# Masking the odd attention tiles with two 32-row products in separate row groups

## The diff under test

In odd tiles each of the two mask products takes 32 rows where it took 128. `tiledh` is a matrix of 128 x 128 whose entry is 1 where row and column agree modulo 32, that is, four identities of 32 side by side in each group of 32 rows. The product for bank 0 uses rows 0 to 31 of `tiledh` and of version 1 of the mask, the one for bank 1 rows 64 to 95 of both; every 32 rows of version 1 are alike. Even tiles stay as they were. The matrix comes as one more load of 64 KB at the start of the six layers, and VectorE turns it into bf16 once.

```diff
@@ -175,6 +175,7 @@
         ropel = sb("ropel", [P, 2, TPB, 2 * DH], scope=late)
         wmask = sb("wmask", [P, 2, GW], BF16, scope=late)
         identh = sb("identh", [P, P], BF16, scope=late)
+        tiledh = sb("tiledh", [P, P], BF16, scope=late)
         kT = sb("kT", [P, 2, PAIRS, HALO + P], scope=late)
         Vp = sb("Vp", [P, NWIN, PAIRS, DH], scope=late)
         tiny = sb("tiny", [P, 2], scope=late)
@@ -286,7 +287,8 @@
             (bg1[:, :], a["bg1"]), (low[:, :, :], a["low"]),
         ]
         wmask32 = m1
-        late_loads = [(rope[:, :, :, :], a["rope"]), (wmask32[:, :, 0:GW], a["wmask"])]
+        tiled32 = m1[:, 0, GW:GW + P]
+        late_loads = [(rope[:, :, :, :], a["rope"]), (wmask32[:, :, 0:GW], a["wmask"]), (tiled32, a["tiled"])]
 
         def load_projection(sp, l, kind, done):
 
@@ -1044,8 +1046,13 @@
             pe.wait_ge(t_qTc, n + 2)
             pe.wait_ge(t_kTc, n + 2)
             for j in range(2):
-                pe.matmul(PS[:, BS + j, :], identh[:, :], wmask[:, ds(first, 1), :], start=True, stop=False,
-                          skip_group_check=True)
+                if half == 1:
+                    r = slice(DH * j, DH * j + WIN)
+                    pe.matmul(PS[:, BS + j, :], tiledh[r, :], wmask[r, 1, :], start=True, stop=False,
+                              skip_group_check=True)
+                else:
+                    pe.matmul(PS[:, BS + j, :], identh[:, :], wmask[:, ds(first, 1), :], start=True, stop=False,
+                              skip_group_check=True)
             for p in range(PAIRS):
                 for w in range(NWIN):
                     for hd in range(2):
@@ -1820,6 +1827,7 @@
             end_phase(dve, PH_ZERO)
             dve.wait_ge(s_load2, 16 * len(late_loads))
             dve.tensor_copy(identh[:, :], ident[:, :])
+            dve.tensor_copy(tiledh[:, :], tiled32)
             dve.tensor_copy(wmask[:, :, :], wmask32[:, :, 0:GW]).then_inc(s_cast, 1)
             dve.wait_ge(s_cast, 1)
             rope_dve(dve, 0)
@@ -1879,6 +1887,7 @@
     first = seen & ~((rows[:, None] < WIN) & (j < WIN))
     m = np.stack([first, seen], 1)
     k["wmask"] = np.where(np.tile(m, (1, 1, GW // KEYS)), 0.0, NEG).astype(f)
+    k["tiled"] = (rows[:, None] % WIN == rows[None, :] % WIN).astype(f)
     return k
 
 
```

## The computation

```python
def local_attention(q, k, v):          # 16 heads of 64, windows of w = 32 queries
    ...
    bk2, bv2 = (look(bk), look(bv))    # keys of the window before and of this one: 64
    mask = (it < jb) | (it > jb + w) | (jb == -1)
    sim = jnp.einsum('bhwie,bhwje->bhwij', bq, bk2) * QK_SCALE
    sim = jnp.where(mask, -jnp.finfo(sim.dtype).max, sim)
    attn = jax.nn.softmax(sim, -1)
    out = jnp.einsum('bhwij,bhwje->bhwie', attn, bv2)
    ...

for i in range(DEPTH):                 # DEPTH = 6
    x = attn_layer(shift_tokens(x), Wqkv[i], q_scale[i], k_scale[i], Wo[i]) + x
    x = ffn_layer(shift_tokens(x), ln_g[i], ln_b[i], W1[i], b1[i], W2[i], b2[i]) + x
```

## The kernel as it stood

| | |
|---|---|
| median of three runs | 4039.33 us |
| the profiled execution | 4038.72 us, span 4036.9 us |
| granted TensorE clock, mean of the span | 0.989 of full speed |
| TensorE products (PE) busy | 3826.9 us, 95% |
| TensorE weight loads (PEld) busy | 2767.2 us, 69% |
| VectorE (DVE) busy | 3094.2 us, 77% |
| ScalarE (ACT) busy | 2558.3 us, 63% |
| GpSimd (POOL) busy | 2078.3 us, 51% |
| chain that ended last | PE 87%, DVE 4%, issue 3%, ACT 2% |
| of it the line of the mask (L1047) | 2% |
| of it the line of the scores (L1054) | 6% |

### Its profile

The page is one execution under the profiler, slowest core; times in us unless marked ns, Lnnn a source line. Parts: engine busy times, 40 slices in busy tenths (PEclk is TensorE's granted clock), DMA queues, the critical chain, the costliest instruction groups (busy, mean ns, idle before and its releaser), DMA issues.

```text
span 4036.9 us, 163488 instructions
## 1 busy us (share of the span) xinstructions
PE 3826.9 (95%) x66536; PEld 2767.2 (69%) x66728; DVE 3094.2 (77%) x3907; ACT 2558.3 (63%) x3786; POOL 2078.3 (51%) x2046
## 2 busy tenths in 40 slices
PE   6889997759999999999999999999999999999998
PEld 3774445536777777777777777777777777777776
DVE  4774448858788888888888888888888888888885
ACT  3225343336677777777777777777777777777775
POOL 0000000036666666666666666666666666666664
PEclk9999999989999999999999999999999999999999
DMA  2000220002222322223232222322232222322222
GB/s 98 0 0 0 85 84 0 0 27 65 64 67 69 79 71 64 69 66 79 68 74 67 62 73 73 74 66 62 66 86 72 62 62 68 88 68 62 67 68 63
DMA packets 150269, 246.24 MB, mean 61 GB/s; under 512 B 36352, under 2 KB 45312, under 8 KB 148800
## 3 DMA queue, kind: packets, MB, share of 16 engines
q1 hardware_dynamic: 150208, 245.41, 23.6%
HBM read 41.72 MB, written 2.23 MB: 11 GB/s over the span
## 4 chain that ended last, share of the span: by engine, by line
PE 87%; DVE 4%; issue 3%; ACT 2%; SPq 1%; POOL 1%; DMA 1%; DVEq 0%; POOLq 0%; ACTq 0%; PEldq 0%
PE PS L982 23%; PE PS L1019 12%; PE PS L1069 9%; PE PS L1081 8%; PE PS L1054 6%; PE PS L1343 3%; PE PS L1327 3%; PE PS L1335 2%; PE PS L421 2%; PE PS L1047 2%; PE PS L443 2%; PE PS L1320 1%; PE PS L431 1%; PE PS L768 1%; PE PS L758 1%
## 5 line engine op out<-in xcount | busy, mean ns | idle before, releaser
L982 PE MATMUL PS<-Wqkv,xt 128*128 128x512 f32 x2304 | 1087.5, 594 | 26.4 <-DVE wmask L1823 22.5
L1220 DVE TENSOR_TENSOR m<-PS,ropel 128x1024 f32<-128x1024 f32 x768 | 903.0, 1217 | 201.5 <-ACT sqk L1092 188.9
L1270 POOL TENSOR_TENSOR m<-m 128x512 f32<-128x512 f32 x384 | 488.7, 1273 | 609.9 <-DVE m L1220 609.6
L1277 POOL TENSOR_TENSOR m<-m,rqk 128x1024 f32<-128x1024 f32 x384 | 726.3, 1902 | 86.6 <-POOL xt L1263 51.8
L982 PEld LDWEIGHTS PS<-Wqkv,xt 128*128 128x128 f32 x2304 | 400.6, 191 | 311.1 <-issue 282.7
L1271 POOL TENSOR_TENSOR m<-m 128x512 f32<-128x512 f32 x384 | 487.9, 1271 | 0.0
L1210 DVE TENSOR_REDUCE ss<-sqk 128x16 f32<-128x1024 f32 x384 | 448.6, 1209 | 0.0
L1019 PEld LDWEIGHTS PS<-ident,m 128*128 128x128 f32 x3072 | 351.8, 141 | 117.5 <-issue 100.6
L1069 PE MATMUL PS<-pT,Vp 64*64 64x32 f32 x24576 | 399.5, 220 | 10.0 <-issue 8.3
L1069 PEld LDWEIGHTS PS<-pT,Vp 64*64 64x64 f32 x24576 | 380.2, 135 | 35.1 <-issue 11.8
L1019 PE MATMUL PS<-ident,m 128*128 128x128 f32 x3072 | 385.9, 274 | 12.7 <-POOL m L1277 11.9
(11 more groups left out here) (220 smaller groups left out, 6463.1 us busy)
## 6 DMA issues: line engine op xcount, KB each, us to landing
Vp<-vst SPq DMA_DIRECT2D x1152, 128.0 KB
Vp<-vst SPq DMA_DIRECT2D x768, 64.0 KB
weight<-spread SPq DMA_DIRECT2D x8, 2048.0 KB, 7.1
Wqkv<-in_Wqkv SPq DMA_DIRECT2D x18, 512.0 KB, 5.0
Wo<-in_Wo SPq DMA_DIRECT2D x24, 128.0 KB, 2.8
X<-in_xT SPq DMA_DIRECT2D x1, 2048.0 KB, 8.7
out_xT<-X SPq DMA_DIRECT2D x8, 256.0 KB, 2.1
W<-in_W SPq DMA_DIRECT2D x6, 341.0 KB, 2.8
```

Source lines behind the costliest of these rows:

```text
L982: mm = pe.matmul(PS[:, bank + j, :], x, Wqkv[:, c0:c0 + GW], start=True, stop=True)
L1220: ins = dve.tensor_tensor(heads(product[:, k, :], DH), heads(two_banks((BQ, BK)[k]), DH), table, ALU.mult)
L1270: pool.tensor_tensor(r[:, :, 0:mid], r[:, :, 0:mid], w[:, :, mid:DH], ALU.add)
L1277: pool.tensor_tensor(r, r, rqk[:, half, k * HEADS:(k + 1) * HEADS].unsqueeze(2).broadcast_to([P, HEADS, DH]), ALU.mult).then_inc((t_rotq, ...
```

## Timing with the edit

Run time stayed within half a per cent, down by 0.25%.

The changed kernel takes 4029.07 us (median of 11 runs, 4022.78 to 4031.51), the kernel before 4039.33 us (11 runs, 4035.41 to 4042.20). The ratio is 0.9975, with a 95% interval from 0.9967 to 0.9983: 7 to 13 us, or 0.17% to 0.33%, faster.

The account below looks back on a forecast made before the run. The prediction took TensorE to set the pace in the layers. From 4039.3 us it took 6.7 us for 96 odd tiles and added 1 us for the new matrix: 4033.6, stated as 4034 us, 8 times in 10 between 4022 and 4048.

Parts of the forecast that it names:

- a net gain of 0.07 us in each of 96 odd tiles: Feed-forward to scores: overlap removes about 0.21 us less some 0.03 stagger, an added division change costs 0.10 to 0.17; 6.7 us.
- The two products run side by side: Mask of an odd tile: two products in different row groups should stream together, removing about 0.21 us.
- The delay of 0.03 us between their starts: Mask pair of an odd tile: a stagger of some 0.03 us, subtracted from the 0.21 us that overlap removes.
- The added change of the array's division: Ahead of the mask in odd tiles: a second change, its weight loads not hidden, costing 0.10 up to 0.17 us.
- TensorE sets the pace, so the gain passes through: In the layers: TensorE products busy 993.71 of 1000 us, VectorE 818.76, so TensorE's saving shows nearly whole in the time.
- 1 us once for the new matrix: Load and copy of the new matrix: about 1 us once, the copy an eighth of the mask's 0.685 us.
- The way to the slower side: Odd tiles: pair runs in turn, second load waiting for first product; added division change costs 0.10 us; about 4050 us.
- The chances: Whole kernel time: 0.37 faster by over 0.2%, 0.43 within 0.2%, 0.20 slower by over 0.2%.

## Looking back

### Why the prediction was right, and which term was too small

The forecast was 4034 us, with 8 chances in 10 for 4022 to 4048: a net gain of 0.07 us in each of 96 odd tiles, and 1 us lost once. The measured median is 4029.07 us. The mechanism and the direction were right, and the gain came out at 10.3 us where 5.3 were forecast.

The main cause of the measured gain is that two mask products in different row groups of TensorE stream at the same time: a pair took 0.39 us where it takes 0.60 us when both are put into the same row group, and with that alone changed the kernel took 4048.96 us in place of 4029.07. From what the overlap saves in a tile, 0.21 us, one more change of the array's division takes back 0.10 us.

- **The two products run side by side: right.** The forecast inferred it from the pace of the scores, whose 128 passes were too fast for column groups alone. The Trainium skill says the same ("TensorE: Matmul & The Clock Gate", Part 3: Packing small matmuls, The mechanism): products in different row groups overlap, with about 4 ns between their starts. The trace agrees: the two start 3 to 4 ns apart, and take 0.39 us together where one takes 384 ns.
- **The delay of 0.03 us between their starts: too large.** It was under 0.01 us. This was the larger part of the error.
- **The added change of the array's division: right in kind, and at the low end of its bounds.** The cost of the array's being divided anew ahead of the mask had been put between 0.10 and 0.17 us, and was 0.10 us. The forecast net of 0.07 us had thus allowed for more than was paid; the net is 0.957 - 0.845 = 0.112 us a tile. Times 96, that is 10.8 us, and 10.3 us were measured. The step that was off is this one term, the net gain of a tile.
- **TensorE sets the pace, so the gain passes through: right.** One more mask product in each odd tile of the kernel before made the stretch from the feed-forward product to the scores 0.215 us longer and moved the median by 20.4 us, where 96 x 0.215 is 20.6. The interval of that run is wide, 12 to 23 us.
- **1 us once for the new matrix: too large.** TensorE's wait for the mask ahead of the layers grew by 0.3 us. The copy in it had been put at an eighth of the mask's 0.685 us, 0.09 us, and took 0.22 us.
- **The way to the slower side** (the pair in turn, and a change of division on top) was put at about 4050 us. It isn't what the change does, but its price was right: with both products in one row group the kernel took 4048.96 us. The reason given, that the second load of weights waits for the first product, was not what held them back there: both loads lay within 0.11 us of the first product's start.
- **The chances**: 0.37 for over 0.2% faster and 0.43 for within 0.2%. The measured 0.25% falls under the first, which had the smaller chance; its interval, 0.17% to 0.33%, holds the bound of 0.2%.

In one table, with the distance from the feed-forward product to the scores as the median of 93 odd tiles of each trace (differences against the 0.957 us of the kernel before, and of medians against the kernel before in the same comparison):

| mask of the odd tile | distance, us | difference x 96 | difference of the medians |
|---|---|---|---|
| one product of 128 rows more | 1.172 | +20.6 | +20.4 |
| two of 32 rows, same row group | 1.058 | +9.7 | +9.8 |
| two of 32 rows, two row groups (the change) | 0.845 | -10.8 | -10.3 |
| two of 64 rows, two row groups | 0.847 | -10.6 | -9.0 |
| eight of 64 rows by 32 columns | 0.751 | -19.8 | -20.8 |

### What to carry to other kernels

Cutting the rows of a product saves nothing by itself (384 ns with 32 rows, 379 with 128); what saves is that a second product runs in the rows set free. Count the changes of the array's division on the way: each cost 0.10 us here, half of the 0.21 us that one product of 512 bf16 columns streams, so two small products between large ones and a differently divided group gain only half of the overlap, and a pair that doesn't overlap loses (9.8 us here). Before dividing, look at how the neighbours divide the array and take the same groups if the work allows it: as eight products in the scores' own groups the mask gave 20.8 us in place of 10.3.

### What was not expected of the hardware

Eight products of 512 columns each, in two row groups and four column groups, ran in hardly more than the time of one: 0.41 us for all, against 384 ns for one of the changed kernel's, at a granted clock of 1.00 in these stretches. The forecast had not thought of this; it was expected only once the changed kernel had been measured.

The weights of a second product in the same row group went in almost without showing in the time. Put into one row group, the pair streamed in turn, its starts 0.226 us apart in the trace (0.60 us recorded for the two), 0.01 us more than the 0.216 us between products of 128 rows.

The Trainium skill ("TensorEngine Tiling (Array Packing)", Tiling Modes, Key Properties) says that changing the tiling mode, not just the tile, drains TensorE. The traces show a cost where that says there is one: 0.10 us between streaming and the next start wherever the division changed ahead of or behind the mask, and none where mask and scores shared it. In these 0.10 us neither a product starts nor a load of weights is recorded. That the array is emptied in them is not shown: in the changed kernel the record of the last feed-forward product runs to 2006.95, past the mask's start at 2006.88, and such ends are modelled.
